# A graph network kernel with its prologue reordered and the two one-hots of its dense chunks swapped between ScalarE and VectorE

### Which function is being tuned?

```python
def _layernorm(x, eps=1e-05): ...            # (x - mean) / sqrt(var + eps)

def gcn_conv(h, row, col, ew, dis, W, b):
    xw = h @ W
    msg = (dis[row] * ew * dis[col])[:, None] * xw[row]
    agg = segment_sum(msg, col, num_segments=3125)
    return agg + (dis * dis)[:, None] * xw + b

def gnn(x, src, dst, edge_weight, ...):      # x 3125x256, 50000 edges, sorted by dst
    h = x
    ew = clip(abs(edge_weight), 1e-06, None)
    deg = segment_sum(ew, dst, num_segments=3125) + 1.0
    dis = rsqrt(deg)
    for W, b, g, be in two_layers:
        h_res = h
        h = gcn_conv(h, src, dst, ew, dis, W, b)
        h = relu(layernorm(h, g, be)) + h_res
    return h

x = x + gnn(_layernorm(x), src, dst, edge_weight, ...)
x = x + ffn(_layernorm(x)[None], ...)[0]     # 8 experts, two hidden layers and an output each
```

### What does the change do?

- Loads: the first layer's weight comes in after the second block of x, the sources after the fourth.
- ScalarE takes over the absolute value of the edge weights, three conversions of index ramps, and the evictions of the transposed destinations and weights; VectorE had them.
- x goes through normalization, transposition, product with the weight and both evictions by pairs of tiles, in two alternating PSUM banks, where it went by four tiles in one buffer. ScalarE's order is one pair normalized, the pair before evicted after its transposition, the pair before that evicted after its product.
- VectorE begins with the statistics of x sooner; destinations and weights come after the first half's statistics, sources, tiles and spans between the degree batches. TensorE runs the last two degree batches after all of x. The sums of the degrees come ahead of the rest of the mask arithmetic.
- `dense_A` is cleared by ScalarE in five pieces instead of GpSimd in one.
- Dense chunks: the wide one-hot, one VectorE instruction before, is made by ScalarE in two, |iota - key| and then relu(w - w|iota - key|). The 128x128 one-hot of the source, two ScalarE instructions before, is one VectorE instruction.

```diff
+XP = [(s, min(2, NT - s)) for s in range(0, NT, 2)]
...
-        for tile, array, s_in in ((ldst, dst, s_dst_in), (lew, edge_weight, s_ew_in), (lsrc, src, s_src_in)):
+        def load_rows(tile, array, s_in):
             t = tile[:, 0:ROW] if array is edge_weight else tile[:, 0:ROW].bitcast(I32)
             sp.dma_start(t[0:G - 1, :], array[0:(G - 1) * ROW].rearrange("(p n) -> p n", n=ROW)).then_inc(s_in, 16)
             sp.dma_start(t[G - 1:G, 0:REST], array[(G - 1) * ROW:E].rearrange("(p n) -> p n", p=1)).then_inc(s_in, 16)
+
+        load_rows(ldst, dst, s_dst_in)
+        load_rows(lew, edge_weight, s_ew_in)
         for b, (s, n) in enumerate(XB[:-1]):
             sp.dma_start(hn[:, s:s + n, :], rows(x, s, n)).then_inc(s_x_in[b], 16)
+            if b == 1:
+                sp.dma_start(gW_sb[:, :, :], gW[0].rearrange("(k p) n -> p k n", p=128)).then_inc(s_gw_in, 16)
+            if b == 3:
+                load_rows(lsrc, src, s_src_in)
         sp.wait_ge(s_pad, 4)
         sp.dma_start(hn[0:LAST, NT - 1, :], x[N - LAST:N, :]).then_inc(s_x_in[-1], 16)
-        sp.dma_start(gW_sb[:, :, :], gW[0].rearrange("(k p) n -> p k n", p=128)).then_inc(s_gw_in, 16)
...
         wide_iota = flat(ring)[:, 0:NT * SLAB_MAX].bitcast(I32)
         p.iota(wide_iota, [[1, NT * SLAB_MAX]], base=0, channel_multiplier=0).then_inc(s_pool, 1)
+        pool.wait_ge(s_pool, 14 + len(list(runs(limits()))) + 2 * len(list(runs(SLAB))))
         pool.wait_ge(s_bo_hi, 1)
         p.tensor_tensor(bo_f[64:TERMS, :], bo_f[64:TERMS, :], bo3[64:TERMS, :].bitcast(F32), ALU.subtract).then_inc(s_bo_lo, 1)
         pool.wait_ge(s_bo_lo, 1)
@@ -575,9 +590,6 @@
         pool.wait_ge(s_wr_hi, 1)
         p.tensor_tensor(wr2[:, :, 1, :], wr_f[:, :, :], wr2[:, :, 0, :].bitcast(F32), ALU.subtract).then_inc(s_wr_lo, 1)
 
-        pool.wait_ge(s_hn_out, 16 * len(XB))
-        pool.wait_ge(s_xT, len(XB))
-        p.memset(dense_A[:, :, :], 0.0).then_inc(s_A_clear, 1)
...
-        def x_norm(b):
-            s, n = XB[b]
-            act.wait_ge(s_rstd_x, 1 if b < 4 else 2)
-            act.wait_ge(s_x_clean, b + 1)
+        def x_norm(p):
+            s, n = XP[p]
+            act.wait_ge(s_rstd_x, 1 if s < first_half else 2)
+            act.wait_ge(s_x_clean, s // BT + 1)
             for t in range(s, s + n):
                 a.activation(hn[:, t, :], hn[:, t, :], ACT.Identity, bias=nmr[:, t:t + 1],
                              scale=rstd[:, t:t + 1]).then_inc(s_hn, 1)
 
+        def x_columns(p):
+
+            o, n = p % 2 * 2 * T, XP[p][1]
+            act.wait_ge(s_xT, p + 1)
+            a.activation(hT[:, :, o:o + n * T], psN[:, p % 2, 0:HALF * n * T].rearrange("p (f t) -> p f t", f=HALF),
+                         ACT.Copy).then_inc(s_xT_sb, 1)
+
+        def x_rows(p):
+
+            s, n = XP[p]
+            act.wait_ge(s_t1, s + n)
+            a.activation(agg[:, s * D:(s + n) * D], psH[:, p % 2, 0:n * D], ACT.Copy).then_inc(s_t1_raw, 1)
+
+        a.activation(bnmr[:, 0:1], eps[:, 0:1], ACT.Sqrt).then_inc(s_table, 1)
+        act.wait_ge(s_ew_in, 32)
+        a.activation(lew[:, ROW:2 * ROW], lew[:, 0:ROW], ACT.Abs).then_inc(s_abs, 1)
+        a.activation(iota[:, :], iota_i[:, :], ACT.Copy).then_inc(s_early_act, 1)
+        a.activation(iota_b[:, :], iota_i[:, 0:16], ACT.Copy).then_inc(s_early_act, 1)
+        a.activation(iota_p[:, :], iota_pi[:, :], ACT.Copy).then_inc(s_early_act, 1)
+        act.wait_ge(s_cols, 1)
+        a.activation(in_groups(dcol), by_column(psE[:, 0, :]), ACT.Copy).then_inc(s_early_act, 1)
+        act.wait_ge(s_cols, 2)
+        a.activation(in_groups(ew), by_column(psE[:, 1, :]), ACT.Copy).then_inc(s_early_act, 1)
+        a.activation(ew3[:, :, 0].rearrange("p (g c) -> p g c", c=C), by_column(psE[:, 1, :]), ACT.Copy).then_inc(s_early_act, 1)
         x_root(0, 0, first_half)
-        for b in range(4):
-            x_norm(b)
-        x_root(1, first_half, NT)
-        for b, (s, n) in enumerate(XB):
-            if b >= 4:
-                x_norm(b)
-            act.wait_ge(s_xT, b + 1)
-            a.activation(hT[:, :, 0:n * T], psN[:, :, 0:n * T], ACT.Copy).then_inc(s_xT_sb, 1)
-            act.wait_ge(s_t1, s + n)
-            a.activation(agg[:, s * D:(s + n) * D], psH_f[:, 0:n * D], ACT.Copy).then_inc(s_t1_raw, 1)
+        for p in range(len(XP) + 2):
+            if p < len(XP):
+                if XP[p][0] == first_half:
+                    x_root(1, first_half, NT)
+                x_norm(p)
+            if 0 <= p - 1 < len(XP):
+                x_columns(p - 1)
+            if p >= 2:
+                x_rows(p - 2)
+        act.wait_ge(s_hn_out, 16 * len(XB))
+        for s in range(0, NT, 5):
+            a.activation(dense_A[:, s:s + 5, :], dense_A[:, s:s + 5, :], ACT.Copy, scale=0.0).then_inc(s_A_clear, 1)
         act.wait_ge(s_const_in, 80)
         a.activation(bo3[:, :], bo_f[:, :], ACT.Copy).then_inc(s_bo_hi, 1)
         a.activation(wr2[:, :, 0, :], wr_f[:, :, :], ACT.Copy).then_inc(s_wr_hi, 1)
         act.wait_ge(s_degv, 1)
...
-        def source_onehots(i):
+        def wide_onehots(i):
 
             for q in dense_chunks(i):
+                w = NT * SLAB[q // C]
                 if q == 0:
                     act.wait_ge(s_key, 1)
-                if q >= NS:
-                    act.wait_ge(s_dense_used, q - NS + 1)
-                oh = one_hot_s[q % NS]
-                a.activation(oh, iota[:, :], ACT.Abs, bias=nsrc[:, q:q + 1]).then_inc(s_dense_abs, 1)
+                    act.wait_ge(s_iota_d, 1)
+                if q >= ND:
+                    act.wait_ge(s_dense_used, q - ND + 1)
+                oh = one_hot_d[q % ND][:, 0:w]
+                a.activation(oh, iota_d[:, 0:w], ACT.Abs, bias=nkey[:, q:q + 1]).then_inc(s_dense_abs, 1)
                 act.wait_ge(s_dense_abs, q + 1)
-                a.activation(oh, oh, ACT.Relu, bias=ones2[:, 0:1], scale=-1.0).then_inc(s_dense_s, 1)
+                a.activation(oh, oh, ACT.Relu, bias=ewd[:, q:q + 1], scale=newd[:, q:q + 1]).then_inc(s_dense_d, 1)
 
...
         for c in range(C):
-            last = q.transpose(psH[:, 0, c * G:(c + 1) * G], ldst[:, ROW + c * 128:ROW + (c + 1) * 128], ident[0:G, 0:G])
+            last = q.transpose(psE[:, 0, c * G:(c + 1) * G], ldst[:, ROW + c * 128:ROW + (c + 1) * 128], ident[0:G, 0:G])
         last.then_inc(s_cols, 1)
         pe.wait_ge(s_rows, 2)
-        q.matmul(psY[:, 1, 0:2 * G], ones_m[:, :], diag[:, :], start=True, stop=True).then_inc(s_cols, 1)
-        pe.wait_ge(s_rows, 3)
         for c in range(C):
-            last = q.transpose(psH[:, 1, c * G:(c + 1) * G], lew[:, ROW + c * 128:ROW + (c + 1) * 128], ident[0:G, 0:G])
+            last = q.transpose(psE[:, 1, c * G:(c + 1) * G], lew[:, ROW + c * 128:ROW + (c + 1) * 128], ident[0:G, 0:G])
         last.then_inc(s_cols, 1)
-        pe.wait_ge(s_rows, 4)
-        for c in range(C):
-            last = q.transpose(psY[:, 0, c * G:(c + 1) * G], lsrc[:, ROW + c * 128:ROW + (c + 1) * 128], ident[0:G, 0:G])
-        last.then_inc(s_cols, 1)
-        def x_block(b):
-
-            s, n = XB[b]
+
+        def sources():
+            pe.wait_ge(s_rows, 3)
+            for c in range(C):
+                last = q.transpose(psY[:, 0, c * G:(c + 1) * G], lsrc[:, ROW + c * 128:ROW + (c + 1) * 128], ident[0:G, 0:G])
+            last.then_inc(s_cols, 1)
+
+        def spans():
+            pe.wait_ge(s_rows, 4)
+            q.matmul(psY[:, 1, 0:2 * G], ones_m[:, :], diag[:, :], start=True, stop=True).then_inc(s_cols, 1)
+
+        def x_transposes(p):
+
+            s, n = XP[p]
             pe.wait_ge(s_hn, s + n)
+            if p >= 2:
+                pe.wait_ge(s_xT_sb, p - 1)
             for f in range(HALF):
                 for t in range(n):
-                    last = q.transpose(psN[:, f, t * T:(t + 1) * T], hn[:, s + t, f * 128:(f + 1) * 128], ident[:, :])
+                    last = q.transpose(psN[:, p % 2, (f * n + t) * T:(f * n + t + 1) * T],
+                                       hn[:, s + t, f * 128:(f + 1) * 128], ident[:, :])
             last.then_inc(s_xT, 1)
+
+        def x_times_w(p):
+
+            s, n = XP[p]
             pe.wait_ge(s_gw_in, 16)
-            pe.wait_ge(s_xT_sb, b + 1)
-            if b == 0:
-                pe.wait_ge(s_ewc, 1)
-            else:
-                pe.wait_ge(s_t1_raw, b)
+            pe.wait_ge(s_xT_sb, p + 1)
+            if p >= 2:
+                pe.wait_ge(s_t1_raw, p - 1)
             for t in range(n):
                 for f in range(HALF):
-                    last = q.matmul(psH_f[:, t * D:(t + 1) * D], hT[:, f, t * T:(t + 1) * T], gW_sb[:, f, :],
-                                    start=f == 0, stop=f == HALF - 1)
+                    last = q.matmul(psH[:, p % 2, t * D:(t + 1) * D], hT[:, f, (p % 2 * 2 + t) * T:(p % 2 * 2 + t + 1) * T],
+                                    gW_sb[:, f, :], start=f == 0, stop=f == HALF - 1)
                 last.then_inc(s_t1, 1)
+
```

(186 more changed lines are left out.)

### What does the profiler show before the change?

One profiled execution on the slowest core, in us unless ns is written; L12 is line 12 of the kernel. 1 busy time (PEld: TensorE's weight loads), 2 busy tenths in 40 slices (PEclk: granted clock), 3 DMA queues, 4 the chain that ended last, 5 costly groups with the idle time before them and its releaser, 6 DMA issues.

```text
span 1168.7 us, 15827 instructions
## 1 busy us (share of the span) xinstructions
PE 997.9 (85%) x5203; PEld 809.9 (69%) x5203; DVE 818.8 (70%) x2026; ACT 502.4 (43%) x920; POOL 628.0 (54%) x651
## 2 busy tenths in 40 slices
PE   1384477989999988883978999999999999999898
PEld 0373354656665765663767888888888888888797
DVE  7855469687869657545676888588788877866754
ACT  0424435243434111112356355454555555557665
POOL 2702577777777777735753676376657656400000
PEclk9987689999999998897989999899999999999999
DMA  5201945444434454524323233332423322110000
GB/s 157 72 20 65 317 142 158 129 125 121 133 111 131 137 169 139 154 76 133 103 81 90 78 95 87 106 92 76 145 64 91 105 91 85 55 45 1 19 1 14
DMA packets 69407, 117.16 MB, mean 100 GB/s; under 512 B 11407, under 2 KB 50790, under 8 KB 69326
## 3 DMA queue, kind: packets, MB, share of 16 engines
q0 software_dynamic: 27552, 75.27, 22.2%
q1 hardware_dynamic: 41774, 40.87, 11.0%
HBM read 99.79 MB, written 16.31 MB: 99 GB/s over the span
## 4 chain that ended last, share of the span: by engine, by line
PE 55%; DVE 20%; issue 6%; ACT 6%; POOL 6%; DMA 5%; DVEq 0%; SPq 0%; ACTq 0%; POOLq 0%
PE psH L1017 18%; PE psE L902 13%; PE psY L1017 8%; POOL ring L607 5%; DMA ring<-table,srcs 4%; PE psH L924 4%; PE psY L924 3%; DVE onehot L1380 3%; ACT hid L760 3%; PE psH L830 2%; PE psY L929 2%; DVE hid_lo L1599 2%; PE psN L968 2%; DVE acc L1663 2%; DVE stats L1445 1%
## 5 line engine op out<-in xcount | busy, mean ns | idle before, releaser
L607 POOL DMA_INDIRECT ring<-table,srcs x574 | 589.5, 1027 | 312.2 <-issue 154.7
L902 PE MATMUL psE<-ring,onehot 128*128 128x256 f32 x1148 | 308.5, 400 | 67.7 <-DMA ring<-table,srcs 60.9
L902 PEld LDWEIGHTS psE<-ring,onehot 128*128 128x128 f32 x1148 | 215.0, 197 | 141.8 <-issue 96.9
L760 ACT ACTIVATE hid<-psH,hid_b,hid_s 128x512 f32<-128x512 f32 (+2 forms) x224 | 163.0, 728 | 191.6 <-PE psH L1017 172.3
L1599 DVE TENSOR_TENSOR hid_lo<-hid,hid_hi 128x512 fp32r<-128x512 f32 (+2 forms) x224 | 140.1, 633 | 146.9 <-ACT hid_hi L763 146.6
L1380 DVE TENSOR_SCALAR onehot<-iota,dm,ew 128x128 f32<-128x128 f32 x574 | 158.4, 360 | 0.3 <-DVE agg L1348 0.3
L763 ACT ACTIVATE hid_hi<-hid 128x512 fp32r<-128x512 f32 (+2 forms) x224 | 131.2, 586 | 7.1
L1017 PE MATMUL psY<-w_hi,hid_hi 128*128 128x256 f32 x400 | 121.1, 303 | 12.6 <-DVE hid_lo L1599 12.6
L1017 PE MATMUL psY<-w_hi,hid_lo 128*128 128x256 f32 x400 | 114.4, 286 | 0.0
L1017 PE MATMUL psY<-w_lo,hid_hi 128*128 128x256 f32 x400 | 114.4, 286 | 0.0
L1436 DVE SCALAR_TENSOR_TENSOR agg<-psE,mask_lo,agg 128x256 f32 x82 | 39.4, 481 | 98.0 <-PE psE L902 96.3
(11 more groups left out here) (252 smaller groups left out, 1437.5 us busy)
## 6 DMA issues: line engine op xcount, KB each, us to landing
ring<-table,srcs POOLq DMA_INDIRECT x574, 2.8
acc<-in_L_ffn_W SPq DMA_DIRECT2D x16, 256.0 KB, 4.2
hn<-in_x SPq DMA_DIRECT2D x6, 512.0 KB, 8.5
normed<-hn SPq DMA_DIRECT2D x6, 512.0 KB, 2.9
table<-agg SPq DMA_DIRECT2D x6, 512.0 KB, 5.3
h_res<-resid SPq DMA_DIRECT2D x5, 512.0 KB, 4.8
h_res<-normed SPq DMA_DIRECT2D x4, 512.0 KB, 5.3
mid<-table SPq DMA_DIRECT2D x1, 2048.0 KB, 13.2
```

The source lines that it names most:

```text
L607: p.indirect_dma_start(ring[:, m % RING, :], None, table[layer], bass.IndirectOffsetOnAxis(ap=srcs[:, col:col + 1], axis=0)).then_inc(s_ga ...
L760: a.activation(hid[:, m, 0:w], psH[:, m, 0:w], ACT.Relu, bias=hid_b[:, l, col:col + 1], scale=hid_s[:, l, col:col + 1]).then_inc(s_hid_fre ...
L902: q.matmul(psE[:, m % 2, 0:D], onehot[:, mc % RING, :], ring[:, mc % RING, :], start=c == 0, stop=c == C - 1).then_inc(s_used, 1)
```

### What were the times without the change?

| | before |
|---|---|
| median of 3 executions | 1165.99 us (1163.36 to 1169.51) |
| the profiled execution | 1170.58 us, span 1168.7 us |
| TensorE matmul busy | 997.9 us (85%) |
| VectorE busy | 818.8 us (70%) |
| GpSimd busy | 628.0 us (54%) |
| ScalarE busy | 502.4 us (43%) |
| DMA | 117.16 MB, mean 100 GB/s |

### What did the forecast say?

VectorE was to set the prologue's pace, TensorE the dense stretch's. Gains of 12.5, 17 and 4.7 us less 3.2 lost sum to 31 us, with 3 us charged for ScalarE: predicted 1138 us, range 1126 to 1152.

### What happened to the run time?

The edit saved 2.6% of the run time.

| | before | after |
|---|---|---|
| median | 1167.06 us (1163.36 to 1169.51, 4 executions) | 1136.99 us (1133.09 to 1139.24, 4) |
| ratio of after to before, 95% interval | | 0.9741 (0.9701 to 0.9782) |
| profiled execution, its span | 1170.58, 1168.7 us | 1135.49, 1133.6 us |
| TensorE / VectorE / ScalarE / GpSimd busy | 997.9 / 818.8 / 502.4 / 628.0 us | 984.5 / 776.5 / 611.5 / 608.9 us |

The kernel is 30.1 us faster by the medians. The two profiled spans are 35.1 us apart: before's was among its slower executions, after's among its faster.

What follows compares the result with a forecast made beforehand.

Steps and rivals of the forecast that it cites:

- Start of the statistics: Prologue: first x statistics at 11.6 us instead of 24.1, with work moved to ScalarE or later; 12.5 us gained.
- VectorE sets the pace from the statistics to the degree matmul: Prologue: with x by pairs in two buffers, VectorE's durations set the length, about 58 us instead of 75; 17 us gained.
- Mask arithmetic, moved behind the degree sums: Prologue: 5.2 us of mask arithmetic moves behind the degree sums, TensorE hides 2 of it; 3.2 us lost.
- The clearing of `dense_A` moved from GpSimd to ScalarE: Prologue: GpSimd's 5.4 us memset, beside which a Newton step took 4.87 us, leaves the path; 4.7 us gained.
- The swap: Layer 1 dense chunks: TensorE busy 59.2 of 60 us, so relieving VectorE gives almost nothing; 3 us charged for ScalarE's load.
- ScalarE nearly full: Dense chunks, 280 to 340 us: two passes add about 26 us to ScalarE's 26.8, making 53 of 60 us.
- The forecast's way to 1169 us: Dense chunks: ScalarE's wide passes cost 50% more, last 50 wide chunks take some 130 us instead of 98; no chance given.

### Why was the prediction right on the total, and wrong in two of its terms?

**Main cause.** The change made the kernel 30.1 us faster (1167.06 to 1136.99 us). With the reorder of the prologue alone it took 1146.16 us, 0.9821 of before; with the swap of the one-hots alone 1160.29 us, 0.9935. So about 21 us come from the prologue and 7.5 us from the swap; in the two traces, which are 35.1 us apart, 27.2 us lie ahead of the first edge matmul and 7.5 us in the dense stretch, from there to the first product of `dense_A`. The largest single part is x's way through the prologue, by pairs of tiles in two buffers: with x again by four tiles through one buffer, and ScalarE's and TensorE's orders of before, the first gather fell back from 97.3 to 113.4 us and the kernel took 1155.5 us, in one execution. There ScalarE waited 21.2 us for TensorE's products and VectorE 11.2 us for TensorE, as before (23.5 and 16.0 us) and not in the changed kernel (5.8 us and none).

**Start of the statistics, 12.5 us forecast: right as an event, wrong as a gain of its own.** The statistics of x start at 11.26 us instead of 24.11. But with VectorE's other instructions of the prologue put back in front of them, the statistics started 12.0 us later and the first gather only 6.6 us later, in one execution. VectorE had the same work in either order; most of the 6.6 us is a wait of 7.29 us, instead of 2.77, for a square root that ScalarE reaches only after normalizing the first 16 tiles of x, and the rest lies in short waits. An early start is worth the waits that it removes.

**VectorE sets the pace from the statistics to the degree matmul, 17 us gained by the forecast, 14.6 measured.** From the first statistics to the degree matmul 75.06 us became 60.46. In the changed kernel VectorE is busy 54.0 of the 60.5 us and waits 3.3 us, for ScalarE's roots; before it was busy 47.3 of 75.1 and waited 16.0 us for TensorE's last degree batch. The pacemaker was named rightly; the stretch was forecast at 58 us, 2.5 us too short.

**Mask arithmetic, moved behind the degree sums, a loss of 3.2 us forecast, 4.3 measured.** VectorE's use of the degree matmul comes 6.38 us behind its start, where it was 2.06; 1.68 us of that is a gap of VectorE at a branch, which used to lie in the wait for TensorE. **The clearing of `dense_A` moved from GpSimd to ScalarE, 4.7 us gained by the forecast, 4.66 measured:** from that use to the first gather 23.81 us became 19.15, as a Newton step of VectorE, which had taken 4.87 us beside GpSimd's memset, took 0.18. No run changed this term alone, nor the copies that went to ScalarE.

By the forecast these four terms came to 31 us and the first gather to 94 us; the traces show 27.8 us and 97.25 us. By the times it is less, 21 us (17 to 25 by the interval of the run with the reorder alone): another trace of before's prologue, in the kernel with only the swap, reached the first gather at 122.2 us instead of 125.0.

**The swap, 3 us lost by the forecast, 7.5 us gained.** This is the step that failed: relieving VectorE was put at almost nothing, because TensorE was busy 59.2 of 60 us in a window of the kernel before, and 3 us were charged for ScalarE's new work. That window does not stand for the stretch: over the whole 270.1 us TensorE was busy 245.95 and idle 24 us. The stretch took 270.1 and 270.4 us in the two kernels with the wide one-hots on VectorE, 262.6 and 262.8 us in the two with them on ScalarE. What it answers to is VectorE's load. With the reorder in place the swap took VectorE from 198.0 to 162.9 us busy, and the stretch lost 7.8 us. An unused statistics instruction of 0.4 us for each dense chunk, with a wait for VectorE's own one-hot before it, brought VectorE to 208.3 us, and the stretch to 274.1 us. That is 0.22 and 0.25 us for each us of VectorE work, or 0.21 in the second case if some 11 us of added wait, an estimate, count as work.

TensorE's account of the 7.8 us has two halves. It was idle for 22.7 us instead of 26.8: 4.1 us of waits for VectorE's additions of the dense sums, which free its PSUM banks, are gone, and shorter waits for gathers (43.0 instead of 46.7 us) are made up for by longer ones for one-hots. And the same matmuls took 239.9 us instead of 243.6, at a mean granted clock of 0.98 instead of 0.97. Between the kernel before and the one with the swap alone the second half is larger: 240.3 us instead of 245.95, at 0.98 instead of 0.96. With the statistics added the matmuls took 243.9 us at 0.96. The clock was thus lower in each run in which VectorE had more to do and TensorE more idle time; no run parts the clock from the waits, and which stalls of VectorE lead to each stays open.

Longer gathers were the nearest rival. GpSimd's gather instructions beside the wide one-hots took 1138 ns, beside statistics 947 ns, and all 201 together 205.6 us, 194.4 after the swap. By the Trainium skill, page "GPSIMD Engine Reference", section "Specifications", GpSimd's memory interfaces are shared with VectorE, with contention with some of VectorE's instructions; the traces agree in so far as one VectorE instruction went with longer gathers and another did not. But the added statistics, which left the gathers at 195.1 us, lengthened the stretch by 11.5 us, so longer gathers are not needed for the effect. An added comparison in their place brought the gathers to 200.1 us and cost 1.6 us more, with 4.6 us more VectorE work. At that rate the 11.2 us by which the swap shortened the gathers are worth 3.6 us at most, an estimate; part of the 1.6 us is the VectorE work. Nor is it VectorE's waits for TensorE to free one-hot buffers: they were 18.9 us with the swap undone, 6.8 us after the swap, and 3.3 us with the statistics added, where the stretch was longest of the three.

**ScalarE nearly full, 53 of 60 us forecast, 57.0 measured, and harmless.** Its 1000-wide passes took 1.11 and 1.22 us where 1.0 was expected from a copy. That copy took no operand per partition; the new passes take one and two, and the one with two is the longer. By the Trainium skill, page "ScalarE: Activation LUTs", section "What ACT_TABLE_LOAD costs", an instruction with a bias operand takes 280 + 0.833 N ns for N columns; the trace agrees, with 385 ns at 125 columns and 1113 ns at 1000. Yet TensorE waited for a wide one-hot only once, 1.2 us: the seven buffers, one and a half steps of the loop, were enough. The forecast's way to 1169 us was wide passes that cost 50% more; they cost 11 and 22% more than it expected.

The total, 28 us forecast and 30 us measured, is close in part by luck, because two misses point in opposite directions: too much for the prologue (31 us, where the traces show 27.8 and the times 21), too little for the swap (3 us lost, where 7.5 were gained).

### What carries over to other kernels?

An engine that is 99% busy in one window of a stretch need not be the bound of the whole stretch: sum its idle time over all of it before calling work on another engine free. Here, where several engines meet in fixed order, moving work off one that was busy for 73% of the stretch paid a fifth to a quarter of that work's length, and a nearly full engine that runs ahead through enough buffers cost one wait of 1.2 us. In this prologue, double buffering the serial chain between two engines paid until the next engine's own sum set the length; moving that engine's work to another place inside its program paid only the waits that it removed.

### What did the runs show of the hardware that was not expected?

The same instructions of the prologue of before ran at two speeds in two traces, the kernel before and then the one with only the swap; TensorE's timeline:

```profile
82.78 5.78 PE L830 MATMUL psH<-gW_sb,hT 128*128 128x256 f32 x16 [1.16 <-issue]
```

```profile
82.27 3.69 PE L832 MATMUL psH<-gW_sb,hT 128*128 128x256 f32 x16 [1.16 <-issue]
```

In 80 to 90 us the mean granted clock was 0.66 in the first, part of the time at the lower of its two levels (1.2 and 2.4 GHz), and 1.00 in the second. From 50 to 80 us TensorE had done the same work in both, busy 25.95 and 25.98 of 30 us, at 1.00. The 16 matmuls differ by 2.1 us, most of the 2.8 us by which the first gathers differ (125.0 and 122.2 us), so the place of one event in one trace of this prologue is uncertain by about so much.
